# A one-core audio tower (frame transform, state-space layer, routed experts): folded transform, joined rows, logits from the output product

### What does this kernel compute?

```python
# frame transform: 256-sample frames with hop 128, window w, 256x128 cosine matrix W
h = jnp.einsum('bfl,l,lk->bfk', frames, w, W)
# state-space layer on u = layernorm(h)
zxbcdt = u @ W_in.T                       # z 256, x 256, B 64, C 64, dt 4
dt = softplus(dt + dt_bias)
xBC = silu(causal_conv4(xBC))
y = scan(dA, dt, B, C, x) + x * D         # 4 heads of 64, 33 steps
y = y * silu(z)
y = y * rsqrt(mean(y * y) + EPS) * norm_w
h = h + y @ W_out.T
# experts on x = layernorm(h), 2112 tokens, 16 experts, 132 tokens each
probs = softmax(x @ gate_w)
scores, tok_idx = top_k(probs.T, 132)     # each expert takes its 132 best tokens
hid = gelu(x[tok_idx] @ w1 + b1)
routed = zeros.at[tok_idx].add((hid @ w2 + b2) * scores[..., None])
shared = gelu(x @ sw1 + sb1) @ sw2 + sb2
out = h + routed + shared
```

### Which lines change?

The parts, in the order in which they act:

- Transform: the symmetry of the cosine matrix is used. VectorE adds a weighted mirrored half to each half frame (`fold`), and one product of 128 rows replaces two. TensorE first runs eight products of ones, and four more behind the transform.
- First norm and decays: the tiles are shared out over three engines, ScalarE loads the table set with both logarithm and exponential at the start, and its silu comes behind the segment exponentials. The products of pair 0, and the projections of pair 2, move ahead of the pair loop. B and C are kept in 128 rows, half of them zero. Of the loop's eight repeated blocks four are written out.
- Logits of tiles 10 to 21: the gate weights, centred over the channels, are multiplied into the transform and into the output matrix, so that 16 further columns of the output product, with those of the transform, give a tile's logits up to its norm's scale, which is multiplied in ahead of the softmax.
- Second norm of tiles 12 to 21 on GpSimd, and their turns on TensorE within the search rounds.
- Shared layer: for pairs 0 to 7 the rows of h go to the result by DMA early, an accumulating DMA adds the bias, ScalarE copies the shared layer's rows out of PSUM in the rounds and an accumulating DMA adds them (`join_rows`). Pairs 8 to 10 are added by VectorE as before.
- Positions and lists: 16-bit ranks and positions, the scan ahead of the offsets' product, and the lists built in two parts of tiles for each half of the experts.
- Gathers: GpSimd gathers 128 rows by a list of zeros, which nothing reads, ahead of the first true gather; 12 gathers go ahead of the scatters instead of 11, and the other four follow every second scatter.

```diff
-            for t in range(T):
...
-                for half in range(2):
-                    mm = pe.matmul(ps_h(t), xT[:, half, t * TOK:(t + 1) * TOK], wtok[:, half * D:(half + 1) * D],
-                                   start=(half == 0), stop=(half == 1))
-                mm.then_inc(h_mm, 1)
+            idle(IDLE_START)
+            for k, (t0, t1) in enumerate(XCUT):
...
+                pe.wait_ge(fold_ok, k + 1)
+                for t in range(t0, t1):
+                    pe.matmul(ps_h(t), xT[:, 0, t * TOK:(t + 1) * TOK], wtok[:, 0:D], start=True, stop=True).then_inc(h_mm, 1)
...
+            project(2)
...
+            g_product(0, 0)
+            turn_x(0, 0)
...
-            turn2(0, 8)
-            logits(0, 4)
-            turn2(8, 12)
-            pe.wait_ge(u2T_sb, 2)
-            l1(0)
-            logits(4, 8)
-            turn2(12, 16)
-            logits(8, 16)
-            turn2(16, T)
-            logits(16, T).then_inc(lg_mm, 1)
+            turn2(0)
+            turn2(1)
+            logits(0)
+            turn2(2)
+            logits(1)
+            logits(2).then_inc(lg_mm, 1)
+            l1(0)
+            l1(1)
             pe.wait_ge(prob_ok, 1)
...
+            l2(0)
...
             for m in range(DIGITS):
                 pe.wait_ge(cmp_ok, m + 1)
                 pe.wait_ge(sign_ok, m + 1)
                 pe.matmul(ps[:, 7, 0:3], same16[:, :], cnt[:, :], start=True, stop=True).then_inc(cnt_mm, 1)
+                if m % 4 == 1 and m < 10:
+                    turn2(3 + m // 4)
                 if m % 2:
+                    l2((m + 1) // 2)
+                else:
                     l1(m // 2 + 2)
-                else:
-                    l2(m // 2)
...
-            for k in range(2):
-                pe.wait_ge(hot_ok, k + 1)
...
-                if k == 0:
-                    l2(9)
-            l2(10)
+            list_part(0, 0)
+            list_part(0, 1)
+            index_column(0)
+            l2(10, (0,))
+            list_part(1, 0)
+            list_part(1, 1)
+            left_columns()
+            index_column(1)
+            l2(10, (1,))
...
+            def copy_rows(p):
+
+                act.wait_ge(l2_mm, p + 1)
+                if p >= 2:
+                    act.wait_ge(acc_st[p % 2], 16 * (p // 2))
+                act.activation(stage[:, p % 2, :, :].rearrange("p j c -> p (j c)"), ps[0:TOK, 4 + p % 2, 0:2 * D],
+                               ACT.Copy).then_inc(rows_ok, 1)
...
             for m in range(DIGITS):
                 act.wait_ge(srch_v, 4 * m + 1)
                 with nc.allow_low_precision(reason="whole numbers up to 297"):
                     act.activation(signs, ge[:, :, :], ACT.Sign, bias=cand[:, 4:5].bitcast(F32),
                                    accum_out=cnt[:, 1:2]).then_inc(sign_ok, 1)
-                gelu(m // 2 + 1, (0, 1) if m % 2 == 0 else (2, 3))
-            gelu(8, (2, 3))
+                if m % 2:
+                    gelu((m + 3) // 2, (0, 1))
+                    if m % 4 == 3 and m < 12:
+                        keep_turned2(3 + m // 4)
+                else:
+                    gelu(m // 2 + 1, (2, 3))
+                    copy_rows(m // 2)
...
+            pool.wait_ge(base_st, 16)
+            eleven = out[0:JOINED * PAIR, :].rearrange("(n r) c -> n (r c)", r=11)
+            pool.dma_start(eleven, a["sb2"][0:11, :].rearrange("(o r) c -> o (r c)", o=1).broadcast_to([JOINED * PAIR // 11, 11 * D]),
+                           accum_op=ALU.add, max_dma_last_dim=11 * D * 4).then_inc(bias_st, 16)
...
+            norm2(N2_P[1:])
...
+            def join_rows(p):
+
+                pool.wait_ge(rows_ok, p + 1)
+                pool.dma_start(out[p * PAIR:(p + 1) * PAIR, :].rearrange("(j p) c -> p j c", p=TOK),
+                               stage[:, p % 2, :, :], accum_op=ALU.add).then_inc(acc_st[p % 2], 16)
+
+            pool.wait_ge(bias_st, 16)
+            join_rows(0)
+            pool.wait_ge(u2p_ok, len(N2_P))
+            round_of(3)
+            shared_bias(8)
+            join_rows(1)
+            round_of(4)
+            shared_bias(9)
+            round_of(5)
+            shared_bias(10)
+            for p in range(2, JOINED):
+                join_rows(p)
 
             pool.wait_ge(tab_st, 16)
+            pool.memset(first_idx[:, :], 0).then_inc(p_step, 1)
+            pool.wait_ge(p_step, 2)
+            pool.indirect_dma_start(first_rows[:, :], None, table_dram, bass.IndirectOffsetOnAxis(first_idx[:, :], 0))\
+                .then_inc(bias_st, 16)
...
-                if e + AHEAD < E:
-                    fetch(e + AHEAD)
+                if e % 2 and AHEAD + e // 2 < E:
+                    fetch(AHEAD + e // 2)
...
-            dve.tensor_tensor(den[:, T - 1:T], rden[:, T - 1:T], valid[0:TOK, :], ALU.mult).then_inc(last_ok, 1)
...
-                if m % 2:
-                    if m == 1:
-                        dve.wait_ge(hb_ok, 1)
-                    add_rows(m // 2)
-
                 dve.wait_ge(cnt_mm, m + 1)
```

More of the change, by code:

```diff
@@ L48 @@
 NORM1 = ((0, 8), (8, 16), (16, T))
[L49 to L52, removed]
+N1_V = ((0, 2), (8, 10, 12, 14, 15), (16, 17, 18, 19, 20, 21))
+N1_A = ((1, 3, 4, 5), (9, 11, 13))
+N1_P = ((6, 7),)
+IDLE_START, IDLE_TURN = 8, 4
+NORM2 = ((0, 12), (12, 20), (20, T))
+EARLY = 10
+DIRECT = T - EARLY
+N2_V = (8, 9)
+N2_A = (0, 1, 2, 3, 4, 5, 6, 7, 11)
+N2_P = (10, 12, 13, 14, 15, 16, 17, 18, 19, 20, 21)
+TURN2 = ((0, 4, 0), (4, 8, 1), (8, 10, 2), (10, 14, 6), (14, 18, 6), (18, T, 6))
+LOOPED = 2
+LOG = E
+OUT = LOG + D + 1
 DIGITS = 15
@@ L286, in steady @@
         def steady(eng, block_):
-            with eng.Fori(0, (PAIRS - 4) // 2) as r:
+            with eng.Fori(0, LOOPED) as r:
                 for q in range(2):
                     block_(2 * r + (3 + q), (3 + q) % 2)
-            for i in range(3 + 2 * ((PAIRS - 4) // 2), PAIRS + 2):
+            for i in range(3 + 2 * LOOPED, PAIRS + 2):
                 block_(i, i % 2)
@@ new lines, in g_product, with turn_x @@
+            def g_product(i, q):
+                if pair(i - 1):
+                    pe.wait_ge(gtri_ok, i)
+                pe.wait_ge(bc_ok, i + 1)
+                for j in range(2):
+                    mm = pe.matmul(G[:, j, :], bs_all[:, q, j * TOK:(j + 1) * TOK], cs_all[:, q, j * TOK:(j + 1) * TOK],
+                                   start=True, stop=True)
+                mm.then_inc(g_mm, 1)
+            def turn_x(i, q):
+                pe.wait_ge(xs_ok, i + 1)
+                for j in range(2):
+                    for c in range(2):
+                        mm = pe.transpose(XR[:, j, c * 128:(c + 1) * 128], xs2[:, q, c, j * TOK:(j + 1) * TOK],
+                                          ident[:, :])
+                mm.then_inc(xtr_mm, 1)
@@ new lines, in gate @@
+            def gate(i):
+                if pair(i - 1):
+                    pe.wait_ge(zs_ok, i)
+                for c in range(2):
+                    mm = pe.matmul(Z[:, c * PAIR:(c + 1) * PAIR], w_in[:, c * 128:(c + 1) * 128],
+                                   tile_of(uT, 2 * i, 2), start=True, stop=True)
+                mm.then_inc(z_mm, 1)
+            def block_mm(i, q):
+                ahead = first_pair(i)
+                if pair(i) and not ahead:
+                    g_product(i, q)
+                if second_pair(i):
+                    gate(i)
+                    turn_x(i, q)
+                if not ahead:
+                    project(i + 2)
+                if pair(i) and not ahead and not second_pair(i):
+                    turn_x(i, q)
+                    gate(i)
@@ new lines, in _, with direct @@
+            pe.wait_ge(rt_ok, 1)
+            pe.matmul(ps[:, 7, 144:144 + E], turned[:, :], gate_w[:, :], start=True, stop=False)
+            pe.matmul(ps[:, 7, 144:144 + E], turned[:, :], gneg[:, :], start=False, stop=True).then_inc(rt_mm, 1)
+            idle(IDLE_TURN)
+            def direct(t0, t1):
+                for t in range(t0, t1):
+                    mm = pe.matmul(ps[0:TOK, 7, 256 + (t - EARLY) * E:256 + (t - EARLY + 1) * E],
+                                   xT[:, 0, t * TOK:(t + 1) * TOK], wg[:, :], start=True, stop=True)
+                return mm
@@ L458, in _ @@
                           start=True, stop=True).then_inc(seg_mm, 1)
+            project(2)
+            pe.wait_ge(ld["w_nat"], 16)
+            pe.wait_ge(seg_ok, 4)
+            for c in range(2):
+                pe.matmul(ps[:, 7, c * E:(c + 1) * E], w_nat[:, c * 128:(c + 1) * 128], gate_w[:, :], start=True, stop=False)
+                mm = pe.matmul(ps[:, 7, c * E:(c + 1) * E], w_nat[:, c * 128:(c + 1) * 128], gneg[:, :], start=False, stop=True)
+            mm.then_inc(rt_mm, 1)
+            g_product(0, 0)
+            turn_x(0, 0)
             pe.wait_ge(prep_v, 1)
@@ L464, in l1 @@
             def l1(p):
+                pe.wait_ge(u2T_sb, sum(t0 <= 2 * p + 1 for t0, _, _ in TURN2))
                 for c in range(HC):
```

(107 more changed lines are left out.)

482 lines of the change are left out of this document (269 added, 213 removed).

### What did one profiled run look like?

One profiled execution on the slowest core, in us unless ns is written; L12 is line 12 of the kernel. 1 busy time (PEld: TensorE's weight loads), 2 busy tenths in 40 slices (PEclk: granted clock), 3 DMA queues, 4 the chain that ended last, 5 costly groups with the idle time before them and its releaser, 6 DMA issues.

```text
span 242.2 us, 4521 instructions
## 1 busy us (share of the span) xinstructions
PE 187.5 (77%) x1438; PEld 171.1 (71%) x1438; DVE 137.0 (57%) x493; ACT 130.0 (54%) x345; POOL 110.4 (46%) x139
## 2 busy tenths in 40 slices
PE   2995949889999999979378898986999998881000
PEld 2995833589999999979268787885979998870000
DVE  0286227377799999795478888879152433333000
ACT  2158696988888888557736666522005555330000
POOL 2036402134676868869910000000557788777510
PEclk9999556979999999999559999998679999998555
DMA  6999983000000000000034101000212233333373
GB/s 159 350 425 425 429 337 108 0 3 0 1 3 0 0 0 0 4 1 0 3 106 120 33 19 33 17 19 17 52 30 66 47 50 46 35 33 33 27 121 57
DMA packets 13399, 19.44 MB, mean 80 GB/s; under 512 B 1613, under 2 KB 11733, under 8 KB 13125
## 3 DMA queue, kind: packets, MB, share of 16 engines
q1 hardware_dynamic: 10084, 15.83, 18.4%
q0 software_dynamic: 3296, 3.38, 9.9%
HBM read 14.71 MB, written 5.58 MB: 84 GB/s over the span
## 4 chain that ended last, share of the span: by engine, by line
PE 49%; DVE 17%; issue 8%; ACT 8%; POOL 7%; DMA 5%; SPq 0%; DVEq 0%; ACTq 0%; POOLq 0%
PE ps L479 9%; PE ps L425 4%; PE ps L615 3%; PE ps L457 3%; PE ps L401 3%; DVE xT L1155 3%; PE ps L416 3%; DMA odd_dram<-work,idx 3%; PE ps L606 3%; PE ps L380 2%; PE ps L356 2%; PE ps L389 2%; PE ps L506 2%; POOL odd_dram L965 2%; PE ps L354 2%
## 5 line engine op out<-in xcount | busy, mean ns | idle before, releaser
L948 POOL DMA_INDIRECT work<-table_dram,idx x16 | 15.7, 981 | 53.1 <-DVE idx L1236 48.6
L828 ACT ACTIVATE work<-ps,biases 128x132 f32<-128x132 f32 x64 | 18.4, 374 | 32.1 <-PE ps L606 32.1
L876 POOL TENSOR_TENSOR work<-work 128x198 f32<-128x198 f32 (+1 forms) x22 | 15.7, 714 | 33.9 <-DVE work L1000 33.7
L1000 DVE SCALAR_TENSOR_TENSOR work<-ps,cols,work 128x186 f32<-128x186 f32 (+1 forms) x66 | 22.6, 400 | 6.2 <-ACT work L658 6.2
L479 PE MATMUL ps<-sw,work 128*99 128x128 f32 x176 | 24.6, 299 | 0.0
L479 PEld LDWEIGHTS ps<-sw,work 128*99 128x99 f32 x176 | 22.4, 185 | 0.2 <-issue 0.2
L801 ACT ACTIVATE work<-ps,biases 128x198 f32<-128x198 f32 x44 | 15.7, 418 | 8.3 <-PE ps L468 8.3
L656 ACT ACTIVATE work<-ps,cols 128x198 f32<-128x198 f32 x33 | 17.1, 519 | 5.1 <-PE ps L354 4.0
L615 PE MATMUL ps<-work,w 128*128 128x132 f32 x128 | 17.6, 280 | 2.9 <-DVE work L1283 2.6
L468 PE MATMUL ps<-uT,sw 128*128 128x198 f32 x88 | 18.6, 358 | 0.0
L615 PEld LDWEIGHTS ps<-work,w 128*128 128x128 f32 x128 | 15.6, 189 | 3.8 <-issue 2.2
(11 more groups left out here) (184 smaller groups left out, 470.7 us busy)
## 6 DMA issues: line engine op xcount, KB each, us to landing
w<-in_w SPq DMA_DIRECT2D x2, 4096.0 KB, 20.0
table_dram<-table SPq DMA_DIRECT2D x1, 1225.1 KB
odd_dram<-zero SPq DMA_DIRECT2D x1, 1056.0 KB
out_rows<-odd_dram POOLq DMA_DIRECT2D x1, 1056.0 KB, 8.5
xT<-in_xT SPq DMA_DIRECT2D x2, 495.0 KB, 7.8
out_rows<-work SPq DMA_DIRECT2D x10, 99.0 KB
xT<-in_xT SPq DMA_DIRECT2D x1, 594.0 KB, 6.8
sw<-in_sw SPq DMA_DIRECT2D x2, 256.0 KB, 5.2
```

Source lines behind the costliest of these rows:

```text
L828: g_ = act.activation(hid[:, e % 2, c, 0:CAP], ps[:, b + c // 2, (c % 2) * CAP:(c % 2 + 1) * CAP], ACT.Gelu_apprx_tanh, bias=b1[:, e * HC ...
L1000: dve.scalar_tensor_tensor(dst[:, :, n:S], src[:, :, 0:S - n], conv_w[:, 4 * c + 3 - n:4 * c + 4 - n], dst[:, :, n:S], ALU.mult, ALU.add). ...
```

### How fast was the old version?

| what | before |
|---|---|
| time, median of 3 runs | 242.93 us (242.71 to 246.0) |
| time of the profiled execution | 244.31 us |
| its span | 242.2 us |
| busy: TensorE, VectorE, ScalarE, GpSimd | 187.5, 137.0, 130.0, 110.4 us |
| the chain that ended last, by engine | PE 49%, DVE 17%, issue 8%, ACT 8%, POOL 7%, DMA 5% |
| granted TensorE clock, mean | 0.874 |

### Faster or slower?

Run time went down by 8.0%.

The kernel with the change takes 224.56 us (median of 4 runs, 221.56 to 226.47) against 242.82 us (4 runs, 240.47 to 246.0): 18.3 us less. The ratio, taken over the runs in the faster of two states that executions show (two of the four with the change, three of the four before), is 0.9201, interval 0.9035 to 0.9366. The execution recorded in the profile took 225.29 us.

What follows compares the result with a forecast made beforehand. The prediction took the kernel as a chain of five stages, each with its own limit, the pair loop bound by TensorE. Savings of 9 + 2 + 6 + 1 + 5 = 23 us gave 220 us, range 212 to 231.

Steps and rivals of the forecast that it cites:

- Logits: Last output product to softmax's end: twelve tiles' logits come with the output product, only statistics and softmax follow; about 6 us saved.
- Front: Before the pair loop: half the transform's matmuls, one table for logarithm and exponential, segment products sooner; 9 us saved.
- First pairs and pair loop: Pair loop bound by TensorE at full clock and unchanged but for 16 more columns; less one root, better first blocks: about 2 us saved.
- Search: Threshold search: 0.42 us row addition leaves VectorE seven times, but normalising, joining transfers and ScalarE's copies enter; 1 us saved.
- Behind the search: After the search: 3.56 us shared product moves ahead, list built in parts, positions 16-bit; 5 us saved.
- Experts and tail: Experts, scatters and final join keep their cost; nothing saved.
- The strongest way to the other side: Search: sign step waits behind copies, GpSimd slows VectorE, 15 rounds each grow 1.5 us; front gives half; 248 us; slower 0.03.

### Why the forecast held, and where its sum was wrong

220 us was forecast with a range of 212 to 231, and 224.6 was measured: the direction and the range held, and the sum of 23 us was 5 us too large. The main cause of the outcome is the stretch from the last pair's state-space product to the search: 21.3 us before, 13.1 us after, 8.2 of the 18.3 us. Most of that is the logits of twelve tiles, which come with the output product and no longer wait for their second norm and turns: with those logits taken again from normalised and turned tiles, all of them ahead of the softmax, the kernel took 229.67 instead of 224.56 us, and the stretch 18.55 us. That the total came out within 5 us is in part luck, since the misses cancel: in the two profiled records logits and the part behind the search gave 2.2 and 0.6 us more than forecast, the front, the pairs, the search and the tail 1.3, 4.1, 0.3 and 1.3 us less, which leaves 18.8 of 23 us.

- Logits, forecast 6 us: 8.2. The mechanism was right; one reading stopped short. The 2.13 us on a one-column VectorE instruction were counted without what held it. They were a wait for GpSimd's addition of the bias to all rows (6.13 us): with that addition held back until behind the softmax the instruction took 0.16 us, and the addition then held another VectorE instruction for 5.31 us; the kernel before became 5.0 us slower in all. With the logits from turned tiles again 2.0 us of the stretch stay gained in this place. The change has no such long GpSimd instruction there any more: its second norm on GpSimd, ten instructions beside the softmax's end, left that same VectorE instruction at 0.44 us (0.32 before).
- Front, forecast 9 us: 7.7 at pair 0's Y product, 5.0 at pair 2's, in the change's own record. The step that failed was to count saved products and table loads as time. Half the transform's products ended it only 2.0 us earlier (17.16 to 15.17), and the first projection came 0.3 us later (19.05 to 19.30): TensorE waited for the folds, its clock was half from about 9.7 to 13.1 us, and the last fold stood behind the norm's sums on VectorE until 13.02. The table order put alone into the kernel before moved the segment products 3.5 us ahead and the time not at all (ratio 0.9983, 0.993 to 1.0035), as pair 0's silus then wait for the last exponential: its Y product came 8.5 us behind it, against 5.0 with the change, which has pair 0's other products ahead. How the 7.7 us divide over the fold, the shares of the first norm and the products moved ahead was not tried one by one. The Trainium skill, page "ScalarE: Activation LUTs", section "Table sets: the hidden batching unit", says that one set holds both logarithm and exponential; the trace agrees, as the change runs both with no load between (25.98 to 26.88 us). Its about 2.7 us a load counts a drain of the engine besides (section "What ACT_TABLE_LOAD costs"); here the kernel before has five loads from 29.88 to 44.45 us, each of 1.28 us with 0.03 us of idle time or less on either side, and the measurement decides.
- What the front gives depends on the clock. In four records whose lists up to there are the same for every engine, VectorE took dt at 24.5, 25.7, 27.4 and 30.8 us, against 30.7 before: a gain between 6.2 us and none. TensorE's clock was full from 14 to 19 us in all four; in the two late ones it then fell to half at 19.2 and 19.7 us, in the two early ones at 24.4 and 26.8. With 17 products of 128 columns put between the narrow ones the clock stayed full in the one record taken, and 4.4 us of added products changed the time by nothing measurable (224.06 us).
- First pairs and pair loop, forecast 2 us gained: 2.7 lost from pair 0's Y product to pair 2's, 0.6 gained behind. The step that failed was to count earlier first blocks as time saved. The loss is not the clock: TensorE had 0.88 of it in this stretch, 0.85 before. It is waits: TensorE was busy for all 11.48 us before and for 11.96 of 14.19 after, and stood 0.60 and 1.04 us for VectorE's taps, the shifted sums of the convolution, and 0.6 us at two other places. At full clock the stretch took 12.51 us, with the same 2.2 us of waits. Moving pair 2's taps ahead on ScalarE didn't make the kernel faster (225.57 us), and what would take these waits away stays open.
- Search, forecast 1 us: 0.7. The row additions left VectorE, but every second round is still set by TensorE's shared product of 1.9 us between two counts (1.90 before).
- Behind the search, forecast 5 us: 3.8 to the first gather and 1.8 more to the first expert. 0.9 to 1.0 us of this is the unread gather: without it the first expert's first product came 1.0 us later after the last comparison. The shared product, the list's parts and the 16-bit positions were not tried one by one.
- Experts and tail, forecast nothing: 1.3 us lost. In the change's record TensorE has 0.51 of its clock from 157 to 167 us, and from expert 0 to expert 15 it takes 33.0 us (32.3 before); other records of nearly the same kernel take 31.8 to 32.1, so that part is not the change's. The last join's DMA ends 12.5 us after its issue instead of 11.9.

The strongest way to the other side that was named was that copies on ScalarE wait for accumulating transfers and GpSimd slows VectorE, by 1.5 us a round. One copy waited 1.26 us, and that round's count 0.89 us behind it; from the first comparison to the last the search took 28.9 us, 29.6 before.

### What carries over to other kernels?

Products saved on TensorE in a front that waits for data are worth what the next engine's start moves, and the clock can take that back: read where a stretch's last wait ends, price it at either clock, and compare the clock of both records before a loss is put down to it. A short instruction that lasts thousands of nanoseconds is a wait; look for what ends at the same time on the engine beside it, and take that one away or make it short, since moving it moved the wait. Work that needs only linear steps, here logits, can ride on an earlier product, with the scale put in afterwards, and leave a serial chain of norm, turn and product.

### What did the runs show of the hardware?

- In one record TensorE's clock fell to half at 19.7 us and stayed there from 20 to 26 us while the engine was recorded as busy for 6.00 of 6 us, on turns (transposes), projections and many products of 4 and 16 columns. When it fell (about 19.2, 19.7, 24.4 and 26.8 us) differed between records of the same instructions. In the one record with products of 128 columns between the narrow ones it was full from 8 to 62 us.
- A VectorE instruction of 0.32 us stood 5.31 us behind one GpSimd instruction of 6.31 us, while one that reads PSUM passed.
- The kernel's first indirect gather cost 0.9 us more than the same gather with another ahead of it: it began 0.6 us later behind its indices and took 1.30 us instead of 1.02. The gather ahead of it, read by nobody, took 1.67 us and paid this in a free moment.
